# Table lookups on two batch tiles at once, four places for the transposed features, and a reordered last tile in a DLRM tower

### What is the reference?

```python
e = jnp.stack([tbl_f[ids[:, f]] for f in range(26)], axis=1)       # written out table by table
combined = jnp.concatenate([dense[:, None, :], e], axis=1)          # (2048, 27, 128)
inter = jnp.einsum('bfd,bgd->bfg', combined, combined)[:, TRIU_I, TRIU_J]
z = jnp.concatenate([dense, inter], axis=1)
h = jnp.concatenate([z, dense], axis=1)                             # 607 columns
h = jnp.maximum(h @ W_top1 + b_top1, 0.0)                           # 512
h = jnp.maximum(h @ W_top2 + b_top2, 0.0)                           # 256
y = h @ W_top3
```

### What does the change do?

A one-hot now covers the 256 samples of two tiles: `look` works per pair of tiles on groups of two tables, 24 matmuls of 256 columns per table, and the ids of a pair of tiles are one contiguous row. VectorE makes each one-hot by eight comparisons with a per-partition scalar instead of one comparison of two tensors. `xt` has four places, packed at 27 columns per sample instead of 32; two of them hold `stage` and `rest` while the tables are split. The lookups of a pair are spread over two iterations, behind the second and the fourth gram unit. The loop ends one tile earlier, and in the last tile the layers of the last full pair stand between the transposes.

```diff
-RING = 5
-CHUNK = 4
+RING = 4
+XT = 4
+HOT_GROUPS = [range(a, a + 2) for a in range(0, NHOT, 2)]
...
-        onehot = sb("onehot", [P, RING, VC, P], BF16)
-        xt = sb("xt", [P, 2, G, Q, SLOTS])
+        onehot = sb("onehot", [P, RING, VC, WIDE], BF16)
+        xt = sb("xt", [P, XT, ROW])
+        stage = xt[:, 2, 0:2 * VC * D].rearrange("p (k c d) -> p k c d", k=2, c=VC)
+        rest = xt[:, 3, 0:2 * VC * D].rearrange("p (k c d) -> p k c d", k=2, c=VC)
-        p_hot = ctx.enter_context(nc.psum_tensor("p_hot", [P, PER_GROUP, P], F32))
+        p_hot = ctx.enter_context(nc.psum_tensor("p_hot", [P, 2, WIDE], F32))
...
+        def looks(t):
+            k = (t + 1) // 2
+            if k >= TILES // 2 or k == 0:
+                return []
+            return [(k, h) for h in (range(FIRST_HALF) if t % 2 else range(FIRST_HALF, NH))]
...
-                dve.tensor_tensor(onehot[:, at % RING, :, :], of.unsqueeze(1).to_broadcast([P, VC, P]),
-                                  row_of[:], ALU.is_equal).then_inc(s_hot, 1)
+                for v in range(VC):
+                    last = dve.tensor_scalar(onehot[:, at % RING, v, :], ids_16[:, k % 2, table, :], row_of[:, v:v + 1],
+                                             None, ALU.is_equal)
+                last.then_inc(s_hot, 1)
...
-            look(0, 0)
-            turn(0, 0)
-            look(0, 1)
-            turn(0, 1)
-            turn(0, 2)
-            look(1, 0)
-            turn(0, 3)
-            look(1, 1)
-            turn(0, 4)
+            for g in range(NG):
+                if g < NH:
+                    look(0, g)
+                turn(0, g)
             pe.wait_ge(s_pads, 3)
-            for t in range(1, TILES):
+            for t in range(1, TILES - 1):
+                ahead = looks(t)
                 turn(t, 0)
                 gram(t - 1, 0)
                 gram(t - 1, 1)
+                for n in ahead[0:1]:
+                    look(*n)
+                if t % 2 == 0 and t >= 4:
+                    layer2(t // 2 - 2)
+                if t % 2 == 1 and t >= 3:
+                    layer1((t - 3) // 2, 0)
+                turn(t, 1)
+                gram(t - 1, 2)
+                if t % 2 == 0 and t >= 4:
+                    layer3(t // 2 - 2)
+                gram(t - 1, 3)
+                for n in ahead[1:2]:
+                    look(*n)
+                turn(t, 2)
+                if t % 2 == 1 and t >= 3:
+                    layer1((t - 3) // 2, 1)
+                turn(t, 3)
                 if t % 2 == 0:
                     turn_pairs(t - 2, t // 2 - 1)
+                for n in ahead[2:3]:
+                    look(*n)
+                if t % 2 == 0:
                     turn_pairs(t - 1, t // 2 - 1)
+                turn(t, 4)
...
+            turn(t, 0)
+            for u in range(UNITS):
+                gram(t - 1, u)
+            layer1(pair, 0)
+            turn(t, 1)
+            layer1(pair, 1)
+            turn(t, 2)
             layer2(pair)
-            gram(t, 2)
+            turn(t, 3)
             layer3(pair)
-            gram(t, 3)
+            turn(t, 4)
+            turn_pairs(t - 1, one)
+            for u in range(UNITS):
+                gram(t, u)
             layer1(one, 0)
+            turn_pairs(t, two)
             layer2(one)
             layer3(one)
-            turn_pairs(t, two)
```

More of the change, by code:

```diff
@@ L35 @@
 FETCH_GROUPS = [range(a, min(a + PER_GROUP, NFETCH)) for a in range(0, NFETCH, PER_GROUP)]
-HOT_GROUPS = [range(a, min(a + PER_GROUP, NHOT)) for a in range(0, NHOT, PER_GROUP)]
+HOT_GROUPS = [range(a, a + 2) for a in range(0, NHOT, 2)]
 NG, NH = len(FETCH_GROUPS), len(HOT_GROUPS)
 EMB_TILES = 3
-RING = 5
-CHUNK = 4
+RING = 4
+XT = 4
+WIDE = 2 * P
 UNITS = 4
+ROW = P * NF + SLOTS - NF
 UG = G // UNITS
@@ L54 @@
 LOADS = 7
+FIRST_HALF = (NH + 1) // 2
 BATCHES = [(t, t + 1) for t in range(0, TILES - 2, 2)] + [(TILES - 2,), (TILES - 1,)]
@@ L59 @@
 PARTS_BEFORE = [sum(len(p) for p in PARTS[:b]) for b in range(len(BATCHES) + 1)]
-WIDE = 2 * P
 def pair_rows():
@@ L85, in build @@
         ids_sb = sb("ids_sb", [P, TILES, NE], I32)
-        ids_16 = sb("ids_16", [P, 2, NHOT, CHUNK * P], I16)
-        row_of = sb("row_of", [P, VC, P], I16)
+        ids_16 = sb("ids_16", [P, 2, NHOT, WIDE], I16)
+        row_of = sb("row_of", [P, VC])
         emb = sb("emb", [P, EMB_TILES, NFETCH, D])
-        stage = sb("stage", [P, 2, VC, D])
-        rest = sb("rest", [P, 2, VC, D])
         parts = sb("parts", [P, NHOT, 3, VC, D], BF16)
-        onehot = sb("onehot", [P, RING, VC, P], BF16)
-        xt = sb("xt", [P, 2, G, Q, SLOTS])
+        onehot = sb("onehot", [P, RING, VC, WIDE], BF16)
+        xt = sb("xt", [P, XT, ROW])
+        stage = xt[:, 2, 0:2 * VC * D].rearrange("p (k c d) -> p k c d", k=2, c=VC)
+        rest = xt[:, 3, 0:2 * VC * D].rearrange("p (k c d) -> p k c d", k=2, c=VC)
         dense_sb = sb("dense_sb", [P, B])
@@ L152, in wait, with features, pairs_bank @@
                 eng.wait_ge(s, value)
+        def features(t, first, n):
+            rows = xt[:, t % XT, 0:P * NF].rearrange("p (g q f) -> p q g f", q=Q, f=NF)
+            return rows[:, :, :, first:first + n]
+        def pairs_bank(t):
+            return ppairs if t < TILES - 1 else p_fetch[:, 0:KP, :]
+        def looks(t):
[3 more added lines that the diff above has]
+            return [(k, h) for h in (range(FIRST_HALF) if t % 2 else range(FIRST_HALF, NH))]
         def width(b):
@@ L159, in _, with load_ids_hot @@
         def _(sp):
[L160 to L165, removed]
+            def load_ids_hot(k):
+                if k >= 2:
+                    sp.wait_ge(s_hot, NHOT * (k - 1))
+                sp.dma_start(ids_16[:, k % 2, :, :].rearrange("p n s -> p (n s)"),
+                             ids_hot[k:k + 1, :].partition_broadcast(P)).then_inc(s_ids_hot[k % 2], 16)
             def load_table(n):
@@ L194, in _ @@
                 sp.dma_start(dst, src).then_inc(s_weights, 16)
[L195 to L198, removed]
+            for k in range(2, TILES // 2):
+                load_ids_hot(k)
+                if k >= 4:
+                    store(k - 4)
+            for b in range(TILES // 2 - 4, len(BATCHES)):
                 store(b)
@@ L205, in _ @@
             pool.memset(ident[:], 0.0).then_inc(s_zero, 1)
-            pool.iota(row_of[:], pattern=[[1, VC], [0, P]], base=0, channel_multiplier=VC,
+            pool.iota(row_of[:], pattern=[[1, VC]], base=0, channel_multiplier=VC,
                       allow_small_or_imprecise_dtypes=True).then_inc(s_row_of, 1)
@@ L238, in turn, with look @@
                 last.then_inc(s_turned, 1)
-            def look(t, h):
-                wait(pe, s_x_hot, NH * t + h)
+            def look(k, h):
+                wait(pe, s_x_hot, NH * k + h)
                 for n, table in enumerate(HOT_GROUPS[h]):
-                    at = NHOT * t + table
+                    at = NHOT * k + table
                     pe.wait_ge(s_hot, at + 1)
-                    if t == 0:
+                    if k == 0:
                         pe.wait_ge(s_part[2], table + 1)
@@ L257, in gram @@
                     pe.wait_ge(s_x_fetch, NG * (t + 1))
-                    pe.wait_ge(s_x_hot, NH * (t + 1))
+                    pe.wait_ge(s_x_hot, NH * (t // 2 + 1))
                     pe.wait_ge(s_x_dense, t + 1)
@@ L264, in gram @@
                     for q in range(Q):
-                        one = xt[:, t % 2, c, q, :]
-                        last = pe.matmul(pgram[SLOTS * q:SLOTS * q + SLOTS, bank, at:at + NJ], one, one[:, 1:NF],
+                        first = (c * Q + q) * NF
+                        last = pe.matmul(pgram[SLOTS * q:SLOTS * q + SLOTS, bank, at:at + NJ],
+                                         xt[:, t % XT, first:first + SLOTS], xt[:, t % XT, first + 1:first + NF],
                                          start=True, stop=True)
@@ L274, in turn_pairs @@
                 wait(pe, s_pe, t)
-                wait(pe, s_y, b)
+                if t < TILES - 1:
+                    wait(pe, s_y, b)
+                else:
+                    pe.wait_ge(s_x_fetch, NG * TILES)
                 for c in range(KP):
-                    last = pe.transpose(ppairs[:, c, :], pairs[:, t % 2, bass.ts(c, P)], ident[:])
+                    last = pe.transpose(pairs_bank(t)[:, c, :], pairs[:, t % 2, bass.ts(c, P)], ident[:])
                 last.then_inc(s_pp, 1)
@@ L326, in _ @@
                 gram(t - 1, 1)
-                if t % 2 == 0:
[L328 to L338, removed]
+                for n in ahead[0:1]:
+                    look(*n)
@@ L339, in _ @@
+                turn(t, 3)
+                if t % 2 == 0:
                     turn_pairs(t - 2, t // 2 - 1)
-                    if t + 1 < TILES:
-                        look(t + 1, 1)
+                for n in ahead[2:3]:
+                    look(*n)
+                if t % 2 == 0:
                     turn_pairs(t - 1, t // 2 - 1)
```

(86 more changed lines are left out.)

### What does the profiler show before the change?

The page is one execution under the profiler, slowest core; times in us unless marked ns, Lnnn a source line. Parts: engine busy times, 40 slices in busy tenths (PEclk is TensorE's granted clock), DMA queues, the critical chain, the costliest instruction groups (busy, mean ns, idle before and its releaser), DMA issues.

```text
span 684.1 us, 17155 instructions
## 1 busy us (share of the span) xinstructions
PE 466.9 (68%) x7972; PEld 399.5 (58%) x7972; DVE 142.0 (21%) x271; ACT 123.0 (18%) x261; POOL 286.9 (42%) x295
## 2 busy tenths in 40 slices
PE   0541175767678685776967588595866868798986
PEld 0530064656567584664847467484665856697865
DVE  1840021212112031120302113021220213133011
ACT  2620011201111011120121112020121102132311
POOL 7877555454533353443434525434452434300000
PEclk9965577777879788896888869787796978999999
DMA  8782111111610111111321101101110111000000
GB/s 252 216 209 50 46 32 41 33 39 34 100 25 24 29 36 32 33 29 28 68 52 32 40 16 37 33 24 36 28 36 25 32 25 33 25 2 3 3 4 1
DMA packets 16697, 31.49 MB, mean 46 GB/s; under 512 B 5481, under 2 KB 10226, under 8 KB 16498
## 3 DMA queue, kind: packets, MB, share of 16 engines
q0 software_dynamic: 9216, 18.89, 10.5%
q1 hardware_dynamic: 7410, 11.50, 7.0%
HBM read 30.36 MB, written 0.01 MB: 44 GB/s over the span
## 4 chain that ended last, share of the span: by engine, by line
PE 63%; issue 20%; another core or an unknown queue 7%; ACT 4%; DMA 3%; DVE 1%; SPq 0%; ACTq 0%; DVEq 0%
PE p_hot L250 28%; PE pgram L266 13%; PE ph L290 9%; PE pmix L300 6%; PE p_fetch L237 5%; DMA stage<-tbl 3%; ACT xt L480 3%; PE pmix L308 1%; DVE rest L396 1%; ACT parts L480 1%; ACT pairs_t L480 1%; ACT h L531 0%; DVE h L427 0%; DVE parts L401 0%
## 5 line engine op out<-in xcount | busy, mean ns | idle before, releaser
L218 POOL DMA_INDIRECT emb<-tbl,ids_sb x288 | 285.2, 990 | 303.7 <-PE p_fetch L237 231.2
L250 PE MATMUL p_hot<-onehot,parts 128*128 128x128 bf16 x3072 | 216.1, 234 | 86.3 <-issue 56.2
L250 PEld LDWEIGHTS p_hot<-onehot,parts 128*128 128x128 bf16 x3072 | 200.5, 106 | 100.9 <-issue 85.3
L266 PE MATMUL pgram<-xt 128*32 128x26 f32 x4096 | 93.1, 211 | 103.4 <-issue 102.8
L266 PEld LDWEIGHTS pgram<-xt 128*32 128x32 f32 x4096 | 71.5, 127 | 129.6 <-issue 128.6
L411 DVE TENSOR_TENSOR onehot<-ids,row_of 128x1024 bf16<-128x1024 int16 x128 | 85.1, 690 | 207.1 <-PE p_hot L250 128.8
L480 ACT ACTIVATE xt<-p_fetch 128x512 f32<-128x512 f32 (+1 forms) x80 | 53.3, 666 | 114.7 <-PE p_fetch L237 113.8
L237 PE MATMUL p_fetch<-ident,emb 128*128 128x128 f32 x288 | 54.1, 311 | 19.4 <-ACT xt L480 17.5
L480 ACT ACTIVATE xt<-p_hot 128x512 f32<-128x512 f32 x32 | 23.5, 736 | 232.8 <-PE p_hot L250 183.3
L290 PE MATMUL ph<-pairs_t,w_sb 128*128 128x256 f32 (+1 forms) x216 | 55.4, 397 | 0.6 <-ACT pairs_t L480 0.6
L237 PEld LDWEIGHTS p_fetch<-ident,emb 128*128 128x128 f32 x288 | 36.8, 157 | 28.3 <-issue 25.3
(11 more groups left out here) (21 smaller groups left out, 77.7 us busy)
## 6 DMA issues: line engine op xcount, KB each, us to landing
emb<-tbl,ids_sb POOLq DMA_INDIRECT x288
stage<-tbl SPq DMA_DIRECT2D x8, 512.0 KB
ids<-ids_hot SPq DMA_DIRECT2D x4, 1024.0 KB
dense_sb<-dense_t SPq DMA_DIRECT2D x1, 1024.0 KB
w_sb<-w1p SPq DMA_DIRECT2D x1, 768.0 KB
w_sb<-w SPq DMA_DIRECT2D x1, 512.0 KB
w_sb<-w1a SPq DMA_DIRECT2D x1, 256.0 KB
w1b_sb<-w1b SPq DMA_DIRECT2D x1, 256.0 KB
```

The costliest lines, as they stand in the source:

```text
L218: pool.indirect_dma_start(out=emb[:, t % EMB_TILES, c, :], out_offset=None, in_=tables[f], in_offset=bass.IndirectOffsetOnAxis(ap=ids_sb[: ...
L250: last = pe.matmul(p_hot[:, n, :], parts[:, table, part, v, :], onehot[:, at % RING, v, :], start=(part == 0 and v == 0), stop=(part == 2 ...
L266: last = pe.matmul(pgram[SLOTS * q:SLOTS * q + SLOTS, bank, at:at + NJ], one, one[:, 1:NF], start=True, stop=True)
```

### How long did it take before?

| | |
|---|---|
| measured, median of 3 runs | 686.33 us (685.92 to 689.11) |
| profiled execution | 685.87 us, its span 684.1 us |
| PE busy | 466.9 us (68% of the span), 7972 matmuls and 7972 weight loads |
| GpSimd busy | 286.9 us (42%), 288 gathers at 990 ns |
| VectorE, ScalarE busy | 142.0 us, 123.0 us |
| mean granted TensorE clock | 0.82; 0.80 from 84 to 600 us, 1.00 from 600 us on |
| one-hots on VectorE | 128 instructions of 690 ns, 85.1 us |
| longest waits of PE after 600 us | 2.8 us for copies into `xt`, 2.5 us for `h`, 1.7 us for `h` on VectorE |

### What happened to the run time?

The edit cost 9.8% of the run time.

The changed kernel took 755.37 us (median of 10 runs, 751.8 to 758.26) against 687.52 us (685.92 to 690.1) for the kernel before: ratio 1.0979, 95% interval 1.0952 to 1.1006. It is slower by a tenth, with 2660 instructions fewer.

What follows compares the result with a forecast made beforehand. TensorE's program order was taken to bound the kernel from 88 us on, its losses mostly waits for instructions while gathers run. Sum: 686 - 18 - 12 - 7 - 5 + 14 = 658 us, range 632 to 688 us.

Steps and rivals of the forecast that it cites:

- the 101.2 us that gram waits for issue: Gram matmuls on TensorE: time in which instructions do not arrive, 101.2 us, left as it is in the sum.
- the way to the other side: Gathers released by three close transposes starve the next gram, 3 us a tile; start saves nothing; about 700 us; slower 0.16.
- Start: Second tile's lookups, begun at 90 us, fit into the stretch starved from 43 to 85 us: about 18 us less.
- Lookups' own waits: Lookups behind the start lose 22.3 us to issue; with half the instructions, 12 us less.
- Lookups' pace: Lookups behind the start: another 7 us less by pace, with 256 columns in one matmul.
- Last tile: Last tile's waits, taken as 2 to 3 us each: 5 us less.
- Copies exposed: Transposes 2, 3, 4 close together, one PSUM bank between: ScalarE copies exposed about 1 us in 14 tiles, 14 us more.

### Why was the prediction wrong?

**The main cause.** The change slowed the kernel by a tenth because it moved the lookups from between the transposes to behind the gram units. Each set of transposes releases gathers on GpSimd; close together they release 14 in a row, about 17 us of GpSimd, and these run beside the gram that follows, whose 128 short matmuls then took 14.7 us in the stretch read, against 1.3 us where no gather ran. Gram's wait for issue rose from 102.8 to 175.9 us. With the lookups alone put back, the changed kernel took 658.27 us and gram waited 101.8 us; with nothing altered but gathers held back until the gram units behind their transposes were done, it took 592.02 us and gram waited 62.9 us. With the lookups alone moved in the old kernel, that one took 780.96 us against 689.77 us, and gram waited 169.7 us.

**The step that failed.** The forecast was 658 us, and its range of 632 to 688 us ended below the measured 755.37 us. The prediction left the 101.2 us that gram waits for issue as they were, at no change, and gave no reason. It had read that time as instructions not arriving while gathers run, and had seen that the transposes come to stand close together, but did not put the two together in the sum: between the transposes gathers had run beside lookups, which waited 22.3 us for issue from 84 to 600 us, and now they run beside gram. It named this chain only as the way to the other side, at 3 us a tile and 700 us in all (its own terms give more: without the 18 us of the start and with 3 us in 14 tiles, 658 + 18 + 42 = 718 us). Measured, it was 73.1 / 16 = 4.6 us a tile in waits, and 86.4 / 16 = 5.4 us with the busy time of gram.

That the forecast of 658 us equals the 658.27 us with the lookups put back is luck: that kernel no longer has the close transposes that the forecast charged 14 us for, its transposes wait for copies 5.0 us more than before (22.5 against 17.5 us), and its second tile began 7.1 us earlier, not 18. In the changed kernel itself the other terms came out so:

- **Start, 18 us less forecast.** The forecast let the lookups of two tiles fit into the stretch in which gathers starve those of one. The transposes of the second tile began at 105.4 us instead of 110.0 us, 4.6 us less. It had read one lookup in 2.8 us from 43 to 85 us; that pace holds from 64 us on, and 34 lookups ran in the whole stretch. The starved stretch ends only some 6 us after the gathers, and they ended later: in the changed kernel the second set of transposes ran at 43.6 us, not at 85 us, and so released four more gathers early; the unbroken row ended at 87.5 us instead of 81.5 us, and the fourth group of lookups still stood behind it.

The timeline of PE at the start, first the one line of the kernel before, then the changed kernel:

```profile
110.04 0.63 PE L237 MATMUL p_fetch<-ident,emb 128*128 128x128 f32 x4 [1.23 <-ACT xt L480]
```

```profile
43.63 0.60 PE L259 MATMUL p_fetch<-ident,emb 128*128 128x128 f32 x4
...
87.76 0.37 PE L272 MATMUL p_hot<-onehot,parts 128*128 128x256 bf16 x1 [2.43 <-issue]
...
95.98 6.92 PE L272 MATMUL p_hot<-onehot,parts 128*128 128x256 bf16 x48
...
105.39 0.63 PE L259 MATMUL p_fetch<-ident,emb 128*128 128x128 f32 x4 [0.64 <-ACT xt L501]
```

- **Lookups' own waits, 12 us less forecast.** Right in sign and larger: before, they waited 22.3 us for issue between 84 and 600 us; in the changed kernel all 39.1 us of such waits lie before 105 us, in the start. The width did it without the move, and the move without the width: wide lookups put back between the transposes show no such wait from 103 to 580 us, and neither do narrow ones, moved in the old kernel, from 110 to 690 us.
- **Lookups' pace, 7 us less forecast.** Wrong in sign in the changed kernel. Lookups per stretch (span, busy and count of PE and of weight loads, ScalarE's copies, granted clock, DMA share, GB/s): the kernel before, the changed kernel, and the changed kernel with its lookups put back:

```profile
110.00:600.00 490.00, 158.56 (x2304) 149.44 (x2304) 17.68 (x24) 0.80 0.15 35
```

```profile
105.00:670.00 565.00, 172.44 (x1200) 134.19 (x1200) 19.35 (x50) 0.75 0.12 32
```

```profile
103.00:580.00 477.00, 153.94 (x1200) 127.43 (x1200) 19.34 (x50) 0.78 0.13 37
```

  172.44 / 1200 = 143.7 ns for 256 columns is 71.9 ns for 128, against 158.56 / 2304 = 68.8 ns before: the granted clock was 0.75 where it had been 0.80, with more starved stretches ahead of the lookups. With the lookups put back it was 153.94 / 1200 = 128.3 ns, 64.1 ns for 128, so it was the place and not the width that spoiled this term. At the full clock 48 wide lookups take 5.36 us (in the kernel with the gathers held back) and 96 narrow ones took 5.37 us: there the width gains nothing per column.
- **Last tile, 5 us less forecast.** From the first transpose of the last tile to the end it took 44.9 us after (711.7 to 756.6) and 42.0 us before (640.6 to 682.6): 3 us more. The forecast took single waits there to be 2 to 3 us long, but the figures that it read are sums: the 2.8 us for copies into `xt` are three waits, the longest 1.0 us. Engines' busy time, clock and DMA in the last tile, before and after:

```profile
640.00:683.00 43.00, 33.47 (x692) 28.54 (x692) 6.32 (x21) 9.36 (x29) 0.00 (x0) 1.00 0.01 3
```

```profile
711.00:757.00 46.00, 36.34 (x693) 31.08 (x692) 6.32 (x21) 9.63 (x29) 0.00 (x0) 0.90 0.01 2
```

  TensorE was busy 2.9 us longer at a granted clock of 0.90 instead of 1.00, and its waits hardly changed (8.8 against 9.3 us). Gram, 128 short matmuls at a stretch and more, waits there twice for issue (0.87 and 2.02 us; once, 1.60 us, before), though no gather runs: such waits are not due to gathers alone.
- **Copies exposed, 14 us more forecast.** About right: transposes waited 29.2 us for copies by ScalarE instead of 17.5 us, and the transposes of pairs waited 7.0 us anew, 18.7 us together.

What stays open: the runs show that gathers running beside gram starve it, and that moving the lookups or the gathers alone moves most of that wait. What holds TensorE up then was not tried: the bytes, the descriptors or the queues of the gathers, or something else. The Trainium skill, page "DMA: Bandwidth & Descriptors", section "Queues, rings and completion order", has every DMA engine take turns between queues one packet at a time; that would let many gather packets delay an instruction block, and no run here shows it. The queue view of the changed kernel does not bear it out in its simple form: no block of instructions started from 317.5 to 342.9 us, yet matmuls of gram came a few at a time, and in the next such stretch a block started and the waits went on.

### What carries over to other kernels?

In this kernel the wide lookups, few and long instructions, lived through short rows of gathers: between the transposes they did not wait for issue from 103 to 580 us, and they waited 0.7 us from 102 to 520 us in the kernel that holds the gathers back to run beside them. The many short matmuls of gram starved beside the same gathers. A long row starves both: at the start one wide lookup came in 2.8 us. So before such a block is moved, ask which transfers its neighbours release, and what will then run beside them. Holding the transfers back with one more wait can be worth more than the change itself: here it turned 755 us into 592 us, 14% below the kernel before. What the same wait would bring in the kernel before was not run.

### What did the runs show of the hardware?

- While gathers run without a break, TensorE comes down to one matmul in 2.8 us at the start (0.37 us of work and 2.43 us of wait), although the mean share of busy DMA from 60 to 95 us is only 0.19. In the row of 14 gathers read above, the short matmuls came at full pace some 3 us after its last gather, 71 in 1.21 us.
- Starved stretches go with a lower granted clock, and so with longer work behind them: the clock, a mean between the levels of 1.2 and 2.4 GHz, was 0.75 from 105 to 670 us in the changed kernel and 0.89 from 102 to 520 us with the gathers held back; the busy time of the lookups was 224.0 us in the one and 197.8 us in the other.
- VectorE made one table's one-hot for 256 samples by eight comparisons in 1.65 to 1.8 us, where one two-tensor comparison made that of 128 samples in 690 ns: for 256 samples 1.7 against 1.4 us, so the one-input form was not faster per sample here.
